# Moving a routing stage's transfers and row normalisations inside a four-layer attention and FFN kernel

### Which function is being tuned?

```python
def _layernorm(x, axis=-1, eps=1e-05):
    m = jnp.mean(x, axis=axis, keepdims=True)
    v = jnp.var(x, axis=axis, keepdims=True)
    return (x - m) / jnp.sqrt(v + eps)
...
x = x + jnp.tanh(g_xattn[1]) * _L1_xattn_ref(_layernorm(x, axis=-1), ctx_1024, ctx_1024, ...)   # 16 heads
...
x = x + jnp.tanh(g_xattn[2]) * _L2_xattn_ref(_layernorm(x, axis=-1), ctx_1024, ctx_1024)        # one head
...
x = x + jnp.tanh(g_xattn[3]) * _L3_xattn_ref(_layernorm(x, axis=-1), ctx_1024, ctx_1024, ...)   # 16 heads
x = x + jnp.tanh(g_ffn[3]) * _L3_ffn_ref(_layernorm(x, axis=-1), ...)
...
def _L3_ffn_ref(x, gate_w, gate_b, w1, b1, w2, b2):
    flat = x.reshape(-1, D)
    logits = flat @ gate_w + gate_b
    topv, topi = lax.top_k(logits, TOP_K)          # TOP_K = 2 of 8 experts
    topw = jax.nn.softmax(topv.astype(jnp.float32), axis=-1).astype(x.dtype)
    ...                                            # gelu FFN of each expert, weighted sum
```

### Which lines change?

Three things move. In `stage_attn` with routing, GpSimd sends seven of a group's eight transfers one group later than before, each at a unit of its own; it, not VectorE, normalises the routing rows, and completes them at once. In both `stage_attn`, VectorE normalises its own rows at unit 6 of two groups ahead, not at unit 0 of the group ahead. In `stage_l2_attn`, VectorE, not GpSimd, normalises the rows two groups ahead.

```diff
-    def normalise(self, v, m):
+    def normalise(self, eng, ops, m):
...
-            ins = nc.vector.tensor_scalar(self.XR[u][:, j, 0, 1:D], p.X[:, b, 1:D], p.mean[:, b:b + 1], p.rstd[:, b:b + 1],
-                                          ALU.subtract, ALU.mult)
+            ins = ops.tensor_scalar(self.XR[u][:, j, 0, 1:D], p.X[:, b, 1:D], p.mean[:, b:b + 1], p.rstd[:, b:b + 1],
+                                    ALU.subtract, ALU.mult)
...
-    PICK, SLOT, NORMALISE = 2, 10, 15
+    PICK, SLOT, NORMALISE, AHEAD = 2, 10, 15, 6
+    SEND = (0, 1, 3, 6, 7, 9, 11, 12)
...
+            def send(n, i):
+
+                if route and n >= 3:
+                    g.wait_ge(s["sc_ready"], n * UG + SEND[i])
+                    route.scatter(g, n - 3, [i])
...
             for n in range(NG):
+                send(n, 1)
                 if n + 1 < NG:
                     split("k", n + 1)
-                if route and n >= 2:
-                    route.complete(g, n - 2)
+                send(n, 2)
                 if route:
                     fold(n)
+                send(n, 3)
                 if n + 1 < NG:
                     split("q", n + 1)
-                if route and n >= 2:
-                    route.scatter(g, n - 2, range(2))
+                for i in range(4, 8):
+                    send(n, i)
                 if n:
                     tail.gpsimd(g, n - 1, (n - 1) % 2)
+                if route and n:
+                    g.wait_ge(tail.rstd_done, n + 2)
+                    if n >= 3:
+                        g.wait_ge(s["aux_full"], turn_of["rows", n - 3] + 1)
+                    route.normalise(g, nc.gpsimd, n - 1)
+                    route.complete(g, n - 1)
                 if route and n >= 2:
-                    route.scatter(g, n - 2, range(2, route.PUTS))
+                    route.scatter(g, n - 2, [0])
+            if route:
+                route.scatter(g, NG - 3, range(1, route.PUTS))
             tail.gpsimd(g, NG - 1, (NG - 1) % 2)
...
             normalise(0)
+            normalise(1)
...
+                    if n + 2 < NG and w == AHEAD:
+                        if n:
+                            v.wait_ge(s["aux_full"], turn_of["x", n] + 1)
+                        normalise(n + 2)
                     if n + 1 < NG:
-                        if w == 0:
-                            normalise(n + 1)
...
-                    if n and route and w == NORMALISE:
-                        v.wait_ge(tail.rstd_done, n + 2)
-                        v.wait_ge(tail.var_ready, n + 1)
-                        if n >= 3:
-                            v.wait_ge(s["aux_full"], turn_of["rows", n - 3] + 1)
-                        route.normalise(v, n - 1)
... stage_l2_attn, GpSimd
-            for t in range(NG + 4):
-                if t + 2 < NG:
-                    g.wait_ge(s["xnT_ps"], t + 1)
-                    normalise(nc.gpsimd, xn_of(t + 2), t + 2).then_inc(s["xn_ready"], 1)
-                if t >= 4:
-                    n = t - 4
-                    tail.gpsimd(g, n, n % 2)
-                    g.wait_ge(tail.rstd_done, n + 3)
-                    normalise(nc.gpsimd, lambda j: xf[:, n * GB + j, :], n).then_inc(s["xf_ready"], 1)
+            for n in range(NG):
+                tail.gpsimd(g, n, n % 2)
+                g.wait_ge(tail.rstd_done, n + 3)
+                normalise(nc.gpsimd, lambda j: xf[:, n * GB + j, :], n).then_inc(s["xf_ready"], 1)
... stage_l2_attn, VectorE, in step t
+                if t + 2 < NG:
+                    v.wait_ge(s["xnT_ps"], t + 1)
+                    normalise(nc.vector, xn_of(t + 2), t + 2).then_inc(s["xn_ready"], 1)
... stage_l3_ffn, GpSimd
-            for m in LAST:
-                route.complete(g, m)
+            route.complete(g, NG - 1)
```

More of the change, by code:

```diff
@@ L1008, in prepare @@
         nc.gpsimd.tensor_tensor(self.rw[:], self.rw[:], self.rw0[:], ALU.subtract).then_inc(self.const_done, 1)
-    def normalise(self, v, m):
-        nc, p, u = self.st.nc, self.p, m % 2
+    def normalise(self, eng, ops, m):
+        p, u = self.p, m % 2
         if m >= 2:
-            v.wait_ge(self.scattered[u], 16 * self.PUTS * (m // 2))
+            eng.wait_ge(self.scattered[u], 16 * self.PUTS * (m // 2))
         if m == 0:
-            v.wait_ge(self.const_done, 7)
+            eng.wait_ge(self.const_done, 7)
         for j in range(GB):
             b = m * GB + j
-            ins = nc.vector.tensor_scalar(self.XR[u][:, j, 0, 1:D], p.X[:, b, 1:D], p.mean[:, b:b + 1], p.rstd[:, b:b + 1],
-                                          ALU.subtract, ALU.mult)
+            ins = ops.tensor_scalar(self.XR[u][:, j, 0, 1:D], p.X[:, b, 1:D], p.mean[:, b:b + 1], p.rstd[:, b:b + 1],
+                                    ALU.subtract, ALU.mult)
         ins.then_inc(self.xr_ready, 1)
@@ L1970, in stage_l2_attn @@
                                     "sc_ready", "max_ready", "exp_done", "pt_ready", "pt_moved", "po_ready", "x_new",
-                                    "W_in", "xn_first", "xf_ready", "xfT_ps", "rot_ready", "logits", "L_ready")}
+                                    "W_in", "xf_ready", "xfT_ps", "rot_ready", "logits", "L_ready")}
         block = st.block()
@@ L2010, in _ @@
             credit(v, (tail.var_ready, 1))
-            normalise(nc.vector, xn_of(0), 0).then_inc(s["xn_first"], 1)
-            normalise(nc.vector, xn_of(1), 1).then_inc(s["xn_first"], 1)
+            for n in range(2):
+                normalise(nc.vector, xn_of(n), n).then_inc(s["xn_ready"], 1)
             for t in range(NG + 4):
@@ L2086, in _ @@
                 if n0 < NG:
[L2087 to L2090, removed]
+                    t_.wait_ge(s["xn_ready"], n0 + 1)
                     if n0:
@@ L2515, in _ @@
             steps = Steps(v, s["v_step"])
-            route.normalise(v, NG - 1)
+            route.normalise(v, nc.vector, NG - 1)
             banks = {m: (yb[m % 2], tb[m % 2]) for m in LAST}
```

### Where does the old version spend its time?

How to read it: one execution, slowest core, us unless ns; L and a number is a source line. 1 busy time by engine, 2 the same in 40 slices (tenths; PEclk the granted TensorE clock), 3 DMA queues, 4 the chain that set the end, 5 groups by cost and what they waited for, 6 DMA issues and landing times. The chain is left out here.

```text
span 1992.4 us, 39067 instructions
## 1 busy us (share of the span) xinstructions
PE 1650.9 (83%) x12668; PEld 1221.0 (61%) x12668; DVE 1267.6 (64%) x3383; ACT 1205.5 (61%) x4191; POOL 785.9 (39%) x763
## 2 busy tenths in 40 slices
PE   4399999599999489999699776998399888849993
PEld 3355554389999356666589664455266566527992
DVE  5599998388888656676477653124357666645554
ACT  2189997199999368788477542333187666713443
POOL 2145554145555511121178781013223343333443
PEclk9799999599999789999899976998599899958996
DMA  3410000100000234342470022000345333242223
GB/s 123 92 84 1 1 1 8 45 25 1 1 1 2 67 77 96 81 107 60 131 249 0 5 81 91 0 0 1 87 108 142 93 102 103 73 149 62 63 61 140
DMA packets 65607, 130.29 MB, mean 65 GB/s; under 512 B 10638, under 2 KB 27073, under 8 KB 63289
## 3 DMA queue, kind: packets, MB, share of 16 engines
q1 hardware_dynamic: 55418, 106.96, 18.7%
q10 hardware_dynamic: 5616, 12.06, 1.9%
q0 software_dynamic: 4384, 8.89, 1.3%
HBM read 92.77 MB, written 52.53 MB: 73 GB/s over the span
## 5 line engine op out<-in xcount | busy, mean ns | idle before, releaser
L1503 ACT ACTIVATE L_E<-L_sc,L_negm 128x128 f32<-128x128 f32 x1024 | 299.1, 402 | 162.7 <-DVE L_negm L1376 162.0
L599 POOL TENSOR_TENSOR B_E<-B_E,B_r 128x512 f32<-128x512 f32 x256 | 267.7, 1046 | 268.1 <-DVE B_r L581 268.1
L593 ACT ACTIVATE B_E<-B_logits,B_m 128x32 f32<-128x32 f32 (+1 forms) x1792 | 362.6, 371 | 9.4 <-DVE B_m L562 8.2
L1376 DVE TENSOR_REDUCE L_negm<-L_sc 128x4 f32<-128x512 f32 x256 | 174.6, 685 | 93.0 <-PE L_sc L1608 83.4
L1606 PE MATMUL L_sc<-KS,L_QS 128*128 128x512 f32 x256 | 144.4, 565 | 64.7 <-DMA L_QS<-L_qsplit 44.9
L562 DVE TENSOR_REDUCE B_m<-B_logits 128x16 f32<-128x512 f32 (+1 forms) x256 | 172.6, 674 | 38.3 <-PE B_logits L553 30.7
L576 DVE TENSOR_REDUCE B_r<-B_E 128x16 f32<-128x512 f32 (+1 forms) x256 | 172.6, 674 | 2.4 <-POOL B_E L599 1.3
L1511 ACT ACTIVATE L_PT<-L_pt 128x512 f32<-128x512 f32 x256 | 166.1, 650 | 5.6 <-DMA picked_rows<-A_ys 5.3
L1616 PE MATMUL L_pt<-ident,L_E 128*128 128x128 f32 x1024 | 159.8, 280 | 1.6 <-ACT L_E L1503 0.8
L551 PE MATMUL B_logits<-B_phihi,B_xhi 128*128 128x512 f32 x256 | 154.1, 602 | 5.1 <-DVE B_philo L538 2.5
L1616 PEld LDWEIGHTS L_pt<-ident,L_E 128*128 128x128 f32 x1024 | 126.5, 145 | 24.9 <-issue 2.5
(11 more groups left out here) (354 smaller groups left out, 3752.8 us busy)
## 6 DMA issues: line engine op xcount, KB each, us to landing
route_rows<-in_F_fill SPq DMA_DIRECT2D x33, 516.0 KB, 20.7
KS<-L_ksplit SPq DMA_DIRECT2D x192, 64.0 KB
L_QS<-L_qsplit SPq DMA_DIRECT2D x42, 256.0 KB
F_xg<-route_rows SPq DMA_DIRECT2D x71, 64.5 KB
ew<-in_expert_w SPq DMA_DIRECT2D x1, 4096.0 KB, 15.4
L_cT<-in_ctxT SPq DMA_DIRECT2D x16, 256.0 KB
L_ksplit<-L_khi SPq DMA_DIRECT2D x16, 256.0 KB, 2.0
L_ksplit<-L_klo SPq DMA_DIRECT2D x16, 256.0 KB, 2.3
```

What stands on the lines that cost most here:

```text
L593: ins = nc.scalar.activation(e[:, cols], self.bank(k)[:, cols], ACT.Exp, bias=self.m[:, k % 4, g:g + 1])
L599: self.st.nc.gpsimd.tensor_tensor(e, e, self.r[:, k % 2, :].unsqueeze(2) .to_broadcast([128, self.ng, self.size]), ALU.mult).then_inc(self ...
L1376: nc.vector.tensor_reduce(negm[:, k % 4, :], sc[k % 2][:].rearrange("p (h k) -> p h k", h=NHG), AX.X, ALU.max, negate=True).then_inc(s["ma ...
L1503: ins = nc.scalar.activation(e[:, h * 128:(h + 1) * 128], sc[k % 2][:, h * 128:(h + 1) * 128], ACT.Exp, bias=negm[:, k % 4, h:h + 1])
```

### How long did it take before?

| | before |
|---|---|
| time, median of 3 runs (lowest to highest) | 1993.16 us (1988.87 to 1999.55) |
| time of the profiled execution / its span | 1994.24 us / 1992.4 us |
| mean granted TensorE clock, share of full speed | 0.899 |
| TensorE busy | 1650.9 us (83%) |
| VectorE busy | 1267.6 us (64%) |
| ScalarE busy | 1205.5 us (61%) |
| GpSimd busy | 785.9 us (39%) |

### Faster or slower?

New time over old: 0.9844, so faster.

The changed kernel takes 1963.62 us (median of 10 runs, 1953.37 to 1973.27) beside 1993.28 us for the kernel before (10 runs): a ratio of 0.9844, 95% interval 0.9816 to 0.9872, or 30 us less.

A forecast was written before the change was run, and what follows sets the result against it. In layer 3's attention the bound was a unit's chain from engine to engine, breaking at group boundaries. Stalls 27 us, clock some 4, VectorE's relief 1.1 and about 1 per boundary, 3 back, layer 2 0: sum 28, predicting 1965 us, range 1950 to 1985.

The forecast's parts named there:

- Five stalls, 27 us, and 4 us of clock: Layer 3's attention, group boundaries: spreading five of six bursts removes about 5 x (6.9 - 1.4) = 27 us, some 4 us of lower clock.
- The burst holds up TensorE's instructions: Layer 3's group boundaries: inferred from coincidence that eight transfers in a row delay TensorE, busy 2.35 of 7 us there.
- The sixth, behind the last group, stays: End of layer 3's attention: the change spreads five of six bursts; the one behind the last group remains, no saving counted.
- the sum: Whole kernel: the predicted gains and costs of the change added up to 28 us saved.
- VectorE relieved by 2 us a boundary, 3 us back for GpSimd's slower rows: Layer 3's boundaries: VectorE sheds 1.1 us and about 1 us; TensorE may wait half a microsecond more, six times: 3 us.
- layer 2's attention at 0, give or take 2 us: Layer 2's attention: VectorE takes 1.1 us per step that GpSimd did in 3.1; net 0, give or take 2 us.
- The way to the other side: Layer 3: each transfer delays TensorE by an eighth-stall, later GpSimd rows hold it: about 2005 us; slower by over 0.5% 0.07.

### Why was the prediction right, and where it was not?

**The main cause.** Eight indirect transfers issued by GpSimd one behind the other hold back the signals by which TensorE tells the other engines that its results are ready, until one to two microseconds after the last is issued; the change takes five of the six such bursts apart. With the spreading alone the kernel took 1956.89 us beside 1988.14 us before (ratio 0.9846, interval 0.9787 to 0.9904), as much as the whole change gains (0.9844, 0.9816 to 0.9872); with the rest of the change but the burst kept it took 1981.91 us. The prediction named this cause and summed it to 28 us; the change gained 30. A boundary of the kernel before shows it:

```profile
1662.89 0.40 PE L1630 MATMUL L_pp<-L_PT,L_OZ 128*32 128x128 f32 x8
...
1668.96 0.96 DVE L1381 RECIPROCAL L_rinv<-L_pp 128x128 f32<-128x128 f32 x1 [5.41 <-DMA picked_rows<-A_ys]
```

The reciprocal needs the product that ended at 1663.29 us. By the trace's times of the semaphores TensorE's signal for it came at 1668.94 us, and the reciprocal started 0.02 us later.

**Five stalls, 27 us, and 4 us of clock.** Sound, and rather small. Take the five groups of layer 3's attention behind which a burst stood, each from one addition of the attention's output to x to the next: with the spreading alone they fell from 204.7 to 167.5 us, 37.2 us less, against 31 forecast; with all of the change they fell to 172.3 us. The 27 us took for all five stalls the longest of the five waits of ScalarE's exponent (6.94 us; the others are 6.20 to 6.58), but left out a second wait of 2.3 us that follows each. The granted clock of the five groups rose from 0.91 to 0.99; no run separates its share.

**"The burst holds up TensorE's instructions."** The right engine, but mostly not by what the prediction saw. It saw gaps of 0.2 to 1.0 us between TensorE's last products at a boundary. The reciprocal above waits for an earlier product, over before these gaps, whose signal was 5.7 us late. In the changed kernel's last burst, which stays, a product that ended at 1717.55 us was signalled at 1725.04 us. In the traces of the eight kernels that were run, within rows of four or more transfers in this attention (from the third issue to 1.5 us behind the last), 209 of 231 signals of TensorE came over 0.06 us behind the end of the matmul before them, and none of 90 of VectorE, ScalarE and GpSimd came so late behind their own work. The delay grows with the row: at most 1.3 us around one to three transfers (changed kernel and spreading alone), 3.9 us around four, 6.2 us around the eight of the kernel before, 7.5 us in the last burst of the changed one. So VectorE and ScalarE are not held themselves: they wait for TensorE's word. The matmul ends are modelled, so whether TensorE also finishes late or is only heard late is not shown.

**"The sixth, behind the last group, stays."** It stays, and grew: the last stretch of the attention, between its last two additions to x, went from 22.6 to 26.2 us. In the kernel before, GpSimd had no rows of the next group to finish ahead of this burst; the change puts all eight transfers behind the finishing of those rows. The burst then leaves 11.4 us behind that stretch's start, not 4.7, and VectorE's wait in it is 11.5 us in place of 4.7. It is not GpSimd's slower normalisation: with the spreading alone, where VectorE normalises, the stretch is 26.1 us too. This 3.6 us was missing from the sum.

**VectorE relieved by 2 us a boundary, 3 us back for GpSimd's slower rows.** Here the sizes were off. TensorE waits only 0.45 us for the rows that GpSimd normalises, where it waited 0.32 us before. But VectorE's own rows, which took 1.02 us at unit 0, take 2.62 us at unit 6 in three of six groups and 1.54 to 2.96 us in the others, where GpSimd is at work on the experts' weights; in layer 1's attention, where GpSimd has no such work, they take 1.11 us at unit 6 in most groups. The five groups of the changed kernel are together 4.8 us longer than with the spreading alone, so the two moves seem to cost there rather than give; in the measured times no difference is seen. The Trainium skill, page "SBUF — State Buffer", section "SBUF: two separate sides", says that VectorE and GpSimd share a pair of SBUF ports by an exclusive lock: where VectorE's operation uses that pair too, whichever starts first keeps it for its whole instruction and blocks the other. The trace agrees: of VectorE's four operations in one such 2.62 us, two end 0.08 us behind GpSimd's cast (1625.32 us) and subtraction (1626.68 us).

**Layers 1 and 2.** The sum put layer 2's attention at 0, give or take 2 us. Right: from the first normalisation to the start of the last one of its output it took 61.9 us before and 61.1 us after. Layer 1's attention, which the change touches too, was left out of the sum; it took 286.3 us before and 288.3 us after. With the spreading alone, where its code is that of before, it took 280.2 us, so a difference of some us between single profiles of that stage says nothing.

**The sum.** That 28 us came so near is partly luck. In the profiles of single executions the spreading gave 37.2 us in the five groups, the other moves took 4.8 us of it back, the last stretch 3.6 us and the groups ahead of the five 1.6 us, which leaves the 27.2 us that layer 3's attention lost.

**The way to the other side.** If each transfer cost its eighth of a stall wherever it went, spreading would have gained nothing; the spreading alone gained 31 us, so it does not. Two rows of four still cost 2.2 us a group over the changed kernel: the cost comes with the row, not with the transfer.

**What stays open.** Why a row of transfers holds back TensorE's signals. It is not the place (with seven in a row in mid group the kernel took 1996.93 us, one run), nor the bytes (rows of 32 bytes left the groups at 38.7 us), nor the rows in a transfer (16 for 128: 38.8 us, as with the whole burst). What all cases share is GpSimd issuing transfer behind transfer with 0.3 us between, and a late signal that in most comes 0.9 to 1.9 us behind the end of the last issue. One thing that no run changed is left as a rival: each transfer raises a semaphore by 16, whatever its bytes or rows, and in the last burst of the changed kernel these raisings come in bunches about 1.26 us apart, as the issues do. Whether TensorE's signals wait behind them is not tested. The runs don't show through what part of the chip the one reaches the other.

### What carries over to other kernels?

When GpSimd has many indirect transfers to issue, send them singly or in pairs, some microseconds apart as here, even if each is small: cutting the bytes or the rows of a burst gave nothing, taking the burst apart gave the whole gain. Look at waits whose named releaser makes no sense: find in the kernel which engine raises the semaphore that is waited for, and compare the end of that engine's work, the time of the signal and the start of the late instruction. Before an operation is moved off a crowded unit, look at what the other engines do where it lands.

### What was not expected of the hardware?

One engine's transfers delay another engine's signals: with TensorE's product done at 1717.55 us by the profile, its semaphore was raised at 1725.04 us, and VectorE, otherwise idle, waited for it while the DMA engines stood at an 11.3% share. That is a stall of the compute engines without any queue near its limit. And a GpSimd transfer of 16 rows takes almost as long to issue as one of 128 (0.84 against 0.96 us), so shorter transfers don't make a burst shorter.
